# Adding the second table's rows in the last stage of a graph layer: by GpSimd's adding loads in place of VectorE

**Profile.** The page is one execution under the profiler, slowest core; times in us unless marked ns, Lnnn a source line. Parts: engine busy times, 40 slices in busy tenths (PEclk is TensorE's granted clock), DMA queues, the critical chain, the costliest instruction groups (busy, mean ns, idle before and its releaser), DMA issues.

```text
span 2745.1 us, 44269 instructions
## 1 busy us (share of the span) xinstructions
PE 2273.4 (83%) x11396; PEld 1778.6 (65%) x11396; DVE 1763.3 (64%) x4489; ACT 1637.6 (60%) x2694; POOL 2042.1 (74%) x1600
## 2 busy tenths in 40 slices
PE   5888878888888888888888888888888888888737
PEld 4666666666766766666666666666666676676624
DVE  5566766666666666666666666666666666666556
ACT  5766656656656666565565565565565565565436
POOL 0278888888888888888888888888888888888720
PEclk9988888888888888888888888888888888888868
DMA  7877666666666666666666666666666666666563
GB/s 250 240 145 133 133 135 133 136 133 130 127 124 121 124 124 123 121 126 123 121 124 124 124 121 125 123 122 122 125 123 122 124 124 123 122 126 115 96 178 144
DMA packets 258492, 364.44 MB, mean 133 GB/s; under 512 B 66208, under 2 KB 173664, under 8 KB 258464
## 3 DMA queue, kind: packets, MB, share of 16 engines
q0 software_dynamic: 153360, 218.34, 47.0%
q1 hardware_dynamic: 103168, 138.77, 17.5%
q10 hardware_dynamic: 1936, 7.01, 0.6%
HBM read 234.32 MB, written 129.64 MB: 133 GB/s over the span
## 4 chain that ended last, share of the span: by engine, by line
issue 38%; POOL 30%; PE 13%; DMA 10%; ACT 4%; DVE 3%; POOLq 1%; SPq 1%; ACTq 0%; DVEq 0%
POOL agg L531 17%; POOL work L511 13%; DMA agg<-work,target 7%; PE z3a L826 3%; PE z L778 2%; PE z3b L826 2%; PE z2a L791 1%; ACT L594 1%; PE z2b L791 1%; DMA x_sb<-x 1%; ACT work L661 1%; ACT work L594 1%; DMA work<-env_d 1%; POOLq L316 1%; PE cps L814 1%
## 5 line engine op out<-in xcount | busy, mean ns | idle before, releaser
L531 POOL DMA_INDIRECT agg<-work,target x784 | 1244.8, 1588 | 247.1 <-issue 229.9
L511 POOL DMA_INDIRECT work<-hn_tab,dst_c x784 | 783.3, 999 | 314.1 <-issue 233.1
L791 PE MATMUL z2a<-a_p,w_p 64*128 64x512 f32 x588 | 244.9, 534 | 349.7 <-DVE a_p L1032 346.1
L826 PE MATMUL z3a<-a_p,f_p 128*128 128x512 f32 x1176 | 485.5, 562 | 0.0
L826 PEld LDWEIGHTS z3a<-a_p,f_p 128*128 128x128 f32 x1176 | 290.5, 254 | 189.5 <-issue 133.1
L1019 DVE TENSOR_TENSOR target<-is_dup,src_c 128x8 int32<-128x8 f32 x98 | 16.4, 168 | 594.8 <-DMA agg<-work,target 594.7
L791 PEld LDWEIGHTS z2a<-a_p,w_p 64*128 64x128 f32 x588 | 121.8, 238 | 397.3 <-DVE a_p L1032 365.9
L843 PE MATMUL wa<-f_p,a_p 128*128 128x256 f32 x2352 | 353.3, 296 | 0.0
L843 PE MATMUL wb<-f_p,a_p 128*128 128x256 f32 x2352 | 351.7, 295 | 0.0
L644 ACT ACTIVATE a_p<-z2a,b_sb 128x512 fp32r<-128x512 f32 x196 | 135.0, 689 | 362.9 <-PE z2a L791 362.4
L826 PE MATMUL z3b<-a_p,f_p 128*128 128x512 f32 x1176 | 314.9, 404 | 0.0
(11 more groups left out here) (168 smaller groups left out, 4036.0 us busy)
## 6 DMA issues: line engine op xcount, KB each, us to landing
src_r_all<-src_rows SPq DMA_DIRECT2D x196, 256.0 KB, 4.1
work<-dist SPq DMA_DIRECT2D x196, 128.0 KB
work<-env_d SPq DMA_DIRECT2D x196, 128.0 KB
work<-agg SPq DMA_DIRECT2D x20, 640.0 KB, 5.2
work<-hn_tab,dst_c POOLq DMA_INDIRECT x784, 3.7
agg<-work,target POOLq DMA_INDIRECT x784
x_sb<-x SPq DMA_DIRECT2D x10, 640.0 KB, 6.1
agg<-own SPq DMA_DIRECT2D x10, 640.0 KB, 4.6
```

The costliest lines, as they stand in the source:

```text
L511: pool.indirect_dma_start(out=hn_g[q][j // 2][:, (j % 2) * HID:(j % 2 + 1) * HID], out_offset=None, in_=hn_tab, in_offset=bass.IndirectOff ...
L531: pool.indirect_dma_start(out=agg[i], out_offset=bass.IndirectOffsetOnAxis(ap=target[q][:, j:j + 1], axis=0), in_=summed[q][j // 2][:, (j ...
L791: i = nc.tensor.matmul(z2[m][:], w23_p[wi][part, m * P:(m + 1) * P], a1_p[q][ai][part, :], start=term == 0, stop=term == 2)
L826: i = nc.tensor.matmul(z3[m][:], f2_p[wi][:, kk, m * P:(m + 1) * P], a2_p[c1][ai][:, kk, :], start=kk + term == 0, stop=kk + term == 3)
```

**Starting point.**

| | us |
|---|---|
| median of 3 executions | 2746.87 |
| lowest, highest | 2744.6, 2747.49 |
| the profiled execution's own time | 2746.97 |
| its span in the profile | 2745.1 |
| the last scattering DMA of the edges starts | 2633.82 |
| the first load of the last stage is issued | 2637.49 |

**Task.**

```python
h = relu(layernorm(x))                                # 6250 nodes x 256
W = filter_network(distances)                         # 100000 edges x 256
msg = (h[col] @ node_w + node_b) * W
agg = segment_sum(msg, row, num_segments=6250)
h2 = h + agg
mu, var = mean(h2, axis=-1), var(h2, axis=-1)
out = (h2 - mu) / sqrt(var + EPS_LN) * ln_g + ln_b
result = x + out * sigmoid(out @ gate_w + gate_b)
```

**Modification.** The second table's rows are no longer loaded into slots of their own and added by VectorE. GpSimd waits until the first table's group has landed in its slot and issues a load of the second table's group that adds to the slot. VectorE's statistics wait for that load. GpSimd issues the first four adding loads ahead of the stores, and each later one at the top of the turn that stores the group five before it. SyncE no longer waits for VectorE's additions between its loads.

```diff
--- before.py
+++ after.py
@@ -165,16 +165,14 @@
         bias_rows = work[0:96, N_ROWS:N_ROWS + 6 * HID].rearrange("p (k b n) -> p k b n", k=3, b=2)
 
         FA_SLOTS = 4
-        FB_SLOTS = 2
         fa = groups(work, 0, FA_SLOTS)
-        fb = groups(work, FA_SLOTS, FB_SLOTS)
 
         def halves_of(t, first, n):
 
             return [t[:, i * G_LEN:(i + 1) * G_LEN].rearrange("p (k n) -> p k n", k=2) for i in range(first, first + n)]
 
-        outT = halves_of(work, FA_SLOTS + FB_SLOTS, 3)
-        sigT = halves_of(work, FA_SLOTS + FB_SLOTS + 3, 1) + halves_of(sb("sig_sb", [P, G_LEN]), 0, 1)
+        outT = halves_of(work, FA_SLOTS, 3)
+        sigT = halves_of(work, FA_SLOTS + 3, 2)
         xT_g = halves_of(own, 0, 4) + halves_of(x_sb, 0, 3) + halves_of(stage, 0, 2)
         xT_g += halves_of(src_r_all[:].bitcast(F32), 0, 1)
         st6 = sb("st6", [P, 2 * G_T, 6])
@@ -242,10 +240,9 @@
         hn_ready = sem("hn_ready")
 
         agg0_in = [sem(f"agg0_in{i}") for i in range(FA_SLOTS)]
-        agg1_in = [sem(f"agg1_in{i}") for i in range(FB_SLOTS)]
+        sum_in = [sem(f"sum_in{i}") for i in range(FA_SLOTS)]
         xT_in = sem("xT_in")
         xT_last = sem("xT_last")
-        added = sem("added")
         f_step = sem("f_step")
         fnrm_ready = sem("fnrm_ready")
         y_ready = sem("y_ready")
@@ -464,8 +461,6 @@
             for g in range(N_GROUPS):
                 wait_past(sp, yT_ready, g - FA_SLOTS + 1)
                 sp.dma_start(fa[g % FA_SLOTS], agg_v[0][g]).then_inc(agg0_in[g % FA_SLOTS], 16)
-                wait_past(sp, added, g - FB_SLOTS + 1)
-                sp.dma_start(fb[g % FB_SLOTS], agg_v[1][g]).then_inc(agg1_in[g % FB_SLOTS], 16)
                 if g == 1:
                     sp.wait_ge(tgt_ready, N_SUPER)
                     sp.dma_start(xT_g[N_GROUPS - 1], xT[N_GROUPS - 1].rearrange("p (k n) -> p k n", k=2)).then_inc(xT_last, 16)
@@ -558,7 +553,16 @@
             for s in range(N_SUPER, N_SUPER + 2):
                 superchunk(s, s // 2, s % 2)
 
+            def add_table(g):
+                slot = g % FA_SLOTS
+                pool.wait_ge(agg0_in[slot], 16 * (g // FA_SLOTS + 1))
+                pool.dma_start(fa[slot], agg_v[1][g], accum_op=ALU.add).then_inc(sum_in[slot], 16)
+
+            for g in range(FA_SLOTS):
+                add_table(g)
             for g in range(N_GROUPS - 1):
+                if g + FA_SLOTS < N_GROUPS:
+                    add_table(g + FA_SLOTS)
                 pool.wait_ge(res_ready, g + 1)
                 pool.dma_start(out[g].rearrange("p (k n) -> p k n", k=2), xT_g[g]).then_inc(stored, 16)
 
@@ -1087,13 +1091,8 @@
                 members = BATCHES[b]
                 n = len(members) * G_T
                 at = slice(members[0] * G_T, members[0] * G_T + n)
-                for g in members:
-                    ve.wait_ge(agg0_in[g % FA_SLOTS], 16 * (g // FA_SLOTS + 1))
-                    ve.wait_ge(agg1_in[g % FB_SLOTS], 16 * (g // FB_SLOTS + 1))
-                    f = fa[g % FA_SLOTS]
-                    V.tensor_tensor(f, f, fb[g % FB_SLOTS], ALU.add).then_inc(added, 1)
                 for j, g in enumerate(members):
-                    ve.wait_ge(added, g + 1)
+                    ve.wait_ge(sum_in[g % FA_SLOTS], 16 * (g // FA_SLOTS + 1))
                     for t in range(G_T):
                         i = V.bn_stats(st6[:, j * G_T + t, :], fa[g % FA_SLOTS][:, t, :])
                 i.then_inc(f_step, 1)
```

**Effect.** Slower: a run takes 0.87% more time than it did.

The changed kernel took 2770.67 us (median of 4 executions, 2766.41 to 2772.5) against 2746.55 us before: a ratio of 1.0087, 95% interval 1.0069 to 1.0104. It is 24 us slower.

What follows compares the result with a forecast made beforehand. It took the last stage's chain of waits, mostly VectorE's serial work of about 19 us per pair of groups, as the bound; +4 (start included), +2 and +2 summed to +8 us, giving 2755 us, range 2746 to 2769.

Steps and rivals of the forecast that it cites:

- The length of an adding load: Last stage, GpSimd's loads that add: each 640 KB load taken to land in 5.2 us, against 3.2 for a plain store.
- size matters less than the packet: Ground for the 5.2 us: 178 ns per 5 KB packet of a plain store, 150 ns per 1 KB of adding scatters.
- What shares the queue and the engines: Last stage, adding loads beside other transfers: no term of its own; 5.2 us was used for every adding load.
- The start: Group 0 of the last stage: adding load lands about 2647, against first addition's end at 2644.4: +2.5 to 3 us.
- Groups 4 and 5: Last stage: group 5's load some 2 us later, then adding load and half the statistics end near 2680: +4 in all.
- Pairs (6,7) and (8,9): Last stage: GpSimd issues adding loads of groups 7 and 9 only after a residual and a store: +2 us each.
- The strongest other way: Last stage: adding load lands in about 3.2 us, every term shrinks by 2, break-even at 2747 us; "same" got 0.26.
- Ahead of the last stage: Everything before the last stage: the prediction gave no term for it; its sum covers the last stage only.

Runs made afterwards that it cites:

- the old addresses: The changed kernel with buffers outT and sigT left at the SBUF addresses they have in the kernel before, nothing else changed: 2770.02 us, ratio 1.0088.

**Why the prediction was wrong.**

The prediction said slower, by 8 us, 2755 us with a range of 2746 to 2769. Its sum was +4 us up to the pair (4,5), of which 2.5 to 3 at the start, and +2 for each of the pairs (6,7) and (8,9), all with one landing time of 5.2 us for an adding load. The direction and the places were right; the time was 2770.67, 24 us above before, and outside the range: the slowdown was three times the forecast one.

**The main cause.** VectorE's additions, 1.45 us a group, were replaced on the path by loads that add. Such a 640 KB load landed in 6.2 us when it had the queue to itself and in 7.7 to 10.0 us at the four places where it lay on the path. Making those loads plain, with the addition left out, brought the kernel from 2770.7 to 2757.1 us. Issuing them up to six groups ahead, still adding, brought it to 2756.7 us. Both together gave 2744.8 us against 2745.8 before. So the loss is long adding loads where they are waited for: either remedy alone takes away some 14 of the 24 us, both take all. Even both bring no gain, because the longer start and group 5 cost what the 8.8 us of additions on the path had cost.

**The length of an adding load, the mis-sized term.** The sum used 5.2 us for every adding load; the four on the path took 10.0, 7.7, 7.9 and 8.0, 12.8 us more in all, where the whole last stage came out 10.4 us worse than the +8. The 5.2 was chosen between a plain store's 3.2 us and nothing measured, on the ground that "size matters less than the packet". That ground failed. Its two prices were not on one footing: the store's 178 ns counts all its 144 packets, the scatters' 150 ns only those with a row, of all 1,872 it is 133. Alone, the adding load measured 6.2 us and 415 ns of an engine per packet, three times the adding scatter's 133 with its 1 KB rows, where a plain load by GpSimd in the same place took 4.1 us and 224 ns. The rows do not tell whether size or direction (the scatters write to HBM, the loads to SBUF) makes that difference. The lone load is 1 us off; the rest of the error is what the next paragraphs say. The Trainium skill, page "DMA: Bandwidth & Descriptors", section "Anatomy of one DMA — SWDGE (gpsimd) path", fits a GpSimd-issued transfer as 2.0 us plus its bytes over 436 GB/s, an estimate of 3.5 us for 640 KB. The plain ones here, 3.2 us for the store and 4.1 for the load, lie about it; the adding one at 6.2 is well above, and the fit has no term for adding.

**What shares the queue and the engines, the step left out.** The sum used one landing time everywhere. In the changed kernel the adding loads of groups 7 and 9 go out 0.55 us behind a store of 640 KB on the same queue, with the adding load ahead (of group 6 or 8) still under way for 2.7 and 1.1 us, and landed in 7.9 and 8.0 us. With the order of store and adding load turned round in each of GpSimd's turns, the one ahead had landed before, they landed in 6.3 and 6.2, and the kernel took 2766.5 us. How much of the 1.6 to 1.8 us is the store's and how much the other load's was not separated.

**The start.** "+2.5 to 3" was 7.1 us: the first statistics began 14.1 us after the stage's first load, against 7.0. The first load landed when forecast, after about 4 us. The adding load behind it took 10.0 us in place of 5.2. The other first loads and one of x were under way at the same time, and the 16 DMA engines were busy for 95% of the time from the stage's first load to the first statistics. The steps can be read off other kernels, as the time from the stage's first load until VectorE has both tables' rows of group 0. It was 5.4 us before; 8.5 with the second table loaded plain by GpSimd beside the first, which also lets SyncE's first loads go out without waiting for additions; 11.8 with that plain load behind the first one; and 14.1 with an adding one. Less the 1.5 us of the addition these steps come to the 7.1 us within rounding: 3.1 for GpSimd's issue with more first loads under way, 3.3 for putting the two loads one behind the other, 2.3 for the adding.

**Groups 4 and 5.** "+4 in all" was 10.2: the 7.1 of the start and 3.1 more. The forecast had the first load of group 5 land some 2 us later and its adding load take 5.2. The first landed 5.3 us later: it waits for a slot, and the late start had moved the freeing of that slot from 27.4 to 34.7 us after the stage's first load. The adding load took 7.7 us.

**Pairs (6,7) and (8,9).** "+2 each" was +4.4 and +3.8 to 4.5 (the turns of a pair grew from 18.9 to 23.3 and 23.4 us; 0.7 came back at the end). The mechanism was as foreseen: GpSimd, held by the residual, issues the load of groups 7 and 9 too late. With the adding loads issued up to six groups ahead of the store, 13 of the 14.1 us of waits in the two pairs disappear. The issue came sooner than forecast, 0.55 us behind the store and not 1; the length, 7.9 us in place of 5.2, made the difference.

**The strongest other way,** an adding load that lands like a plain store in 3.2 us so that all breaks even, did not come true: not even a plain load by GpSimd landed that fast, the fastest took 4.0 us. Plain loads in the changed kernel's order left it at 2757.1 us, because they took 5.4 to 7.7 us where they were exposed. Only plain loads with the earlier issue broke even.

**Ahead of the last stage** the prediction saw nothing. The medians of the kernels with adding loads differ from before by some 6 us more than their profiled last stages explain: 24.1 against 18.4 for the changed kernel, 10.6 against 4.7 with the loads issued further ahead, 20.4 against 14.7 with the order turned round, 23.9 against 17.0 with the old addresses. With the loads plain it was 11.0 against 7.8, and with the loads both plain and issued ahead -1.0 against -0.9. In part that is the one execution that was profiled: the changed kernel's was its fastest, 4.3 us below the median. What comes before the last stage is in the last section; this term of the sum, put at nothing, is a few microseconds, and its cause stays open.

**What to carry to other kernels.**

An addition that a load does for an engine is not free: here it nearly doubled the load's time on the DMA engines (415 against 224 ns per packet), and it put the two loads one behind the other where they had run side by side. No kernel here gained by it: issued up to six groups ahead, with 1 us of waits left in the last two pairs, it still took 2756.7 us against 2746.1, as the start and the pair before stayed late. What it costs depends first on whether an engine waits for it. Before moving work to a queue, look at what its engine waits for ahead of the new issue and at which large transfer goes out just before it; moving the independent plain load to GpSimd's queue, with the addition left on VectorE, cost 0.07%, at most 0.17% by its interval.

**What the runs showed of the hardware.**

The long stage in front, whose instructions are the same in all kernels, was slower in each kernel that holds direct adding loads (loads of whole groups, other than the scatters). The kernel before, the changed kernel, and the one with its loads made plain, in the list of the costliest groups:

```profile
L531 POOL DMA_INDIRECT agg<-work,target x784 | 1244.8, 1588 | 247.1 <-issue 229.9
```

```profile
L526 POOL DMA_INDIRECT agg<-work,target x784 | 1249.8, 1594 | 246.1 <-issue 228.3
```

```profile
L526 POOL DMA_INDIRECT agg<-work,target x784 | 1245.2, 1588 | 246.0 <-issue 227.1
```

A scatter takes GpSimd 1588 ns in the mean before, 1588 and 1585 in the two kernels with plain loads in place of adding ones and 1588 with VectorE adding and GpSimd loading; it takes 1594 to 1596 ns in the four with adding loads (the changed one, and those with the loads issued further ahead, with store and load turned round, and with the old addresses). The medians are 1576 to 1577 ns in the former four and 1587 to 1588 in the latter. From the first scatter to the last it is 2489.2 to 2491.1 us in the former four and 2493.3 to 2498.1 in the latter. So 2 to 9 us go there, a part of the 24. In the traces of these four the first load of the last stage is issued 1.0 (the changed kernel), 1.5, 7.5 and 5.6 us later than before, in those of the other three between 1.7 us sooner and 0.3 later. The longer scatters come with the direct adding loads, which run only after that stage. Eight profiled executions show that the two go together; by what means was not tried and stays open.
